# Graph layer on one core: the attribute chain moved two halves ahead, and the output finished in 25 chunks inside the loop

## What was changed

The first pass of each attribute chain moves by one half: `attr_hi` and `attr_mid` of the half two ahead run in the last two turns of a half, `attr_r` too, and `attr_lo` of the next half runs in its first turn. The queue of SyncE puts each transpose ahead of the loads of the half behind it. The output of a chunk of 125 consecutive nodes is formed inside the loop, one chunk in each unit, by a copy on ScalarE (`own_copy`), a copy on VectorE (`chunk`), two matmuls (`final`), one VectorE instruction (`finish`) and a store from ScalarE's queue; the last chunk comes after the loop. `x_sb` is loaded a second time in rows of chunks, and `hT` is laid out by node number. Blocks whose edges could still reach a chunk already finished are counted in the prologue (`early`, `n_early`) and the count is added to the one that turns on the slow path at the end.

```diff
@@ -28,7 +28,8 @@
 AGGW = SWEEPS * SWEEP
 NP = 125
 NC = N // NP
-NQ = NC // 5
+OWN_S, CHUNK_S, FINAL_S, STORE_S = 2, 4, 6, 7
+LIMS = -(-(BLOCKS + UNIT) // UNIT)
 CHUNKS = [(0, 9), (9, 17), (17, NC)]
 SHARES = [(5, 3, 1), (3, 4, 1), (4, 3, 1)]
 assert [sum(n) for n in SHARES] == [c1 - c0 for c0, c1 in CHUNKS]
@@ -84,7 +85,7 @@
     AX = mybir.AxisListType
     x_v = x.rearrange("(p c) f -> p c f", p=NP)
-    out_v = out.rearrange("(p c) f -> p c f", p=NP)
+    x_rows = x.rearrange("(c p) f -> p c f", p=NP)
     h_dram = nc.dram_tensor("h_rows", [N, D], fp32, kind="Internal").ap()
     h_v = h_dram.rearrange("(p c) f -> p c f", p=NP)
@@ -116,7 +117,8 @@
         stats = sb("stats", [NP, NC, 6])
         stat = sb("stat", [NP, 6, NC])
         h_part = sb("h_part", [NP, NC, NPARTS, D], bf16)
-        hT = sb("hT", [D + 2, NC, NP])
+        hT = sb("hT", [D + 2, N])
+        hT_v = hT[0:D, :].rearrange("d (p c) -> d c p", c=NC)
         aggT = sb("aggT", [D, AGGW])
         dst_sb = sb("dst_sb", [P, TPAD], i32)
@@ -126,7 +128,15 @@
         base_b = sb("base_b", [P, BPAD])
         base_i = sb("base_i", [1, BPAD], i32)
         outside = sb("outside", [P, 2])
+        lim_i = sb("lim_i", [1, LIMS * UNIT], i32)
+        lim = sb("lim", [1, LIMS * UNIT])
+        early = sb("early", [1, BLOCKS])
+        n_early = sb("n_early", [1, 1])
         misfits = sb("misfits", [1, 1], i32)
+
+        own_chunk = sb("own_chunk", [D + 2, NP])
+        agg_chunk = sb("agg_chunk", [D, NP])
+        fin_sb = sb("fin_sb", [NP, D])
         iota_i = sb("iota_i", [P, SWEEP], i32)
         iota_f = sb("iota_f", [P, SWEEP])
...
@@ -230,8 +242,7 @@
         ps_count = ps_g[peg_bank(1, 2)][0:1, 0:1]
-        ps_out = [ps_g[0], ps_g[1], ps_l1[0], ps_l1[1], ps_l2[0]]
-        assert len(ps_out) == NQ
+        ps_fin = ps_l2[(FINAL_S - 1) % 2][0:NP, BLOCK * D:(BLOCK + 1) * D]
         one_t = ps_l2[1][0:ED, 0:TILE]
@@ -245,11 +256,16 @@
                 sp.dma_start(x_sb[0:112, c0:c1], x_v[0:112, c0:c1]).then_inc(x_in[q], 16)
                 sp.dma_start(x_sb[112:NP, c0:c1], x_v[112:NP, c0:c1]).then_inc(x_in[q], 16)
-            def load_half(u, k):
+            def load_attr(u, k):
                 h = 2 * u + k
                 wait_count(sp, ar_done, h - 1)
                 sp.dma_start(nat[k][:, :, :], attr[h]).then_inc(nat_in[k], 16)
+
+            def load_half(u, k):
+
+                h = 2 * u + k
+                load_attr(u, k)
                 wait_count(sp, srcx_done, h - 1)
                 if not (known(u) and h == 0):
                     last_tiles = src_rows[bass.ds(h * HTILES + HTILES - PMAX, PMAX), :]
@@ -280,20 +296,26 @@
                     sp.wait_ge(part, q + 1)
                 sp.dma_start(h_v[0:112, c0:c1], h_sb[0:112, c0:c1]).then_inc(h_out, 16)
                 sp.dma_start(h_v[112:NP, c0:c1], h_sb[112:NP, c0:c1]).then_inc(h_out, 16)
+            sp.dma_start(x_sb[0:112, :], x_rows[0:112, :]).then_inc(row_io, 16)
+            sp.dma_start(x_sb[112:NP, :], x_rows[112:NP, :]).then_inc(row_io, 16)
             transpose(0, 0)
-            load_half(1, 0)
-            transpose(0, 1)
-            load_half(1, 1)
-            transpose(1, 0)
-            with sp.Fori(2, UNITS) as u:
-                load_half(u, 0)
-                transpose(u - 1, 1)
-                load_half(u, 1)
-                transpose(u, 0)
+            for k in range(2):
+                transpose(k, 1 - k)
+                load_half(1, k)
+            with sp.Fori(1, UNITS - 1) as u:
+                transpose(u, 1)
+                load_half(u + 1, 0)
+                transpose(u + 1, 0)
+                load_half(u + 1, 1)
+            transpose(UNITS - 1, 1)
             load_half(UNITS, 0)
-            transpose(UNITS - 1, 1)
+            load_attr(UNITS, 1)
             transpose(UNITS, 0)
-            with sp.If(flag_on(sp) > 0):
+            flag = flag_on(sp)
+            sp.wait_ge(fin_done, NC)
+            sp.dma_start(out[(NC - 1) * NP:NC * NP, :], fin_sb[:, :]).then_inc(row_io, 16)
+            sp.wait_ge(row_io, 32 + 16 * NC)
+            with sp.If(flag > 0):
                 def load_tile(t):
                     wait_count(sp, m_gather, 16 * t)
                     sp.dma_start(idx_one[:, :], src_rows[bass.ds(t, 1), :].rearrange("t p -> p t")
...
@@ -316,6 +338,7 @@
             pool.iota(diff[:, :], [[1, P]], base=0, channel_multiplier=-1).then_inc(iota_set, 1)
             pool.iota(first_i[:, :], [[1, 1]], base=0, channel_multiplier=NC).then_inc(iota_set, 1)
             pool.iota(iota_i[:, :], [[1, SWEEP]], base=0, channel_multiplier=0).then_inc(iota_set, 1)
+            pool.iota(lim_i[:, :], [[NP, LIMS], [0, UNIT]], base=-NP, channel_multiplier=0).then_inc(iota_set, 1)
             pool.memset(aggT[:, :], 0.0).then_inc(agg_zero, 1)
             def gather(u, k, tiles):
@@ -400,10 +423,20 @@
                 wait_count(act, l2_done, b - 1)
                 a.activation(r_sb[s % 2][0:D, :], ps_l1[s % 2][0:D, :], ACT.Relu).then_inc(relu_done, 1)
+            def own_copy(c):
+
+                act.wait_ge(l2_done, UNIT * c + FINAL_S)
+                a.copy(own_chunk[:, :], hT[:, bass.ds(c * NP, NP)]).then_inc(own_done, 1)
+
+            def store(c):
+
+                act.wait_ge(fin_done, c + 1)
+                act.dma_start(out[bass.ds(c * NP, NP), :], fin_sb[:, :]).then_inc(row_io, 16)
+
             def node_evacuate(i):
                 act.wait_ge(node_ps, i + 1)
                 n = min(4, NC - 4 * i)
-                a.copy(hT[0:D, 4 * i:4 * i + n, :],
+                a.copy(hT_v[:, 4 * i:4 * i + n, :],
                        ps_g[i % 2][0:D, 0:n * NP].rearrange("p (c n) -> p c n", c=n)).then_inc(node_sb, 1)
             def turn(u, s, last=False):
@@ -414,15 +447,20 @@
                 if early:
                     node_evacuate(2 * s)
                 relu(u, s)
-                if q == 0 and not last:
-                    attr_hi(*((u + 1, 0) if k else (u, 1)))
-                if q == 1 and not last:
-                    attr_mid(*((u + 1, 0) if k else (u, 1)))
+                if q == 2 and not last:
+                    attr_hi(u + 1, k)
+                if q == 3 and not last:
+                    attr_mid(u + 1, k)
                 if early and 2 * s + 1 < NODE_TASKS:
                     node_evacuate(2 * s + 1)
-
-            attr_hi(0, 0)
-            attr_mid(0, 0)
+                if s == OWN_S and not (known(u) and u == 0):
+                    own_copy(u - 1)
+                if s == STORE_S and not (known(u) and u == 0):
+                    store(u - 1)
+
+            for k in range(2):
+                attr_hi(0, k)
+                attr_mid(0, k)
             for s in range(UNIT):
                 if s == 1:
                     act.wait_ge(h_dve, len(CHUNKS))
@@ -432,11 +470,14 @@
                     act.wait_ge(hr_done, 1)
                     a.copy(h_part[:, :, 1], tmp_n[:, :, :]).then_inc(hmid_done, 1)
                 turn(0, s)
+            act.wait_ge(node_sb, NODE_TASKS)
+            act.wait_ge(own_rows, 1)
             with act.Fori(1, UNITS) as u:
                 for s in range(UNIT):
                     turn(u, s)
             for s in range(REST):
                 turn(UNITS, s, last=True)
+            own_copy(NC - 1)
             with act.If(flag_on(act) > 0):
                 def tile_step(t):
                     act.wait_ge(m_t, t + 1)
@@ -472,12 +513,12 @@
                                                ident[0:NP, 0:NP])
                 last.then_inc(node_ps, 1)
-            def own(q):
-
-
-                for c in range(5):
-                    mm(ps_out[q][0:NP, c * D:(c + 1) * D], hT[:, 5 * q + c, :], ws_sb[:, :],
-                       start=(c == 0), stop=False)
+            def final(c):
+
+                pe.wait_ge(own_done, c + 1)
+                mm(ps_fin, own_chunk[:, :], ws_sb[:, :], start=True, stop=False)
+                pe.wait_ge(chunk_done, c + 1)
+                mm(ps_fin, agg_chunk[:, :], wn_sb[:, :], start=False, stop=True).then_inc(fin_ps, 1)
             def layer1(u, s):
                 b = UNIT * u + s
@@ -494,6 +535,8 @@
                 if j == 0:
                     pe.wait_ge(relu_done, b + 1)
                     wait_count(pe, msg_done, b - 1)
+                    if s == FINAL_S - 1 and not (known(u) and u == 0):
+                        final(u - 1)
                 last = mm(ps_l2[s % 2][:, j * D:(j + 1) * D], r_sb[s % 2][:, j * TILE:(j + 1) * TILE],
                           w2_sb[:, :], start=True, stop=True)
                 if j == BLOCK - 1:
@@ -562,25 +605,18 @@
             with pe.Fori(1, UNITS) as u:
                 for s in range(UNIT):
                     turn(u, s)
-            pe.wait_ge(own_rows, 1)
             for s in range(REST):
                 turn(UNITS, s, last=True)
-                if s == 0:
-                    pe.wait_ge(evac_done, peg_before(UNITS, 0))
-                    own(0)
```

(111 more changed lines are left out.)

## What the kernel has to compute

```python
h = jnp.maximum(_layernorm(x, axis=-1), 0.0)            # x: 3125 x 96
# 103125 edges, sorted by dst; edge_attr: 103125 x 17
e = jax.nn.relu(edge_attr @ W1.T + b1)                  # layer 1: 17 -> 96
w = e @ W2.T + b2                                       # layer 2: 96 -> 96
msg = w * h[src]
agg = jax.ops.segment_sum(msg, dst, num_segments=3125)
out = x + jax.nn.relu(h @ Ws.T + bs + agg @ Wn.T + bn)
```

## The kernel as it stood

| | |
|---|---|
| measured, median of 3 runs | 904.74 us (896.45 to 906.4) |
| profiled execution, own time | 898.92 us |
| its span | 897.1 us |
| PE busy | 793.6 us (88%) |
| PEld busy | 711.6 us (79%) |
| DVE busy | 557.5 us (62%) |
| ACT busy | 216.9 us (24%) |
| POOL busy | 650.8 us (73%) |
| DMA | 80.64 MB, mean 90 GB/s |

### Profiler output for the unedited kernel

The page is one execution under the profiler, slowest core; times in us unless marked ns, Lnnn a source line. Parts: engine busy times, 40 slices in busy tenths (PEclk is TensorE's granted clock), DMA queues, the critical chain, the costliest instruction groups (busy, mean ns, idle before and its releaser), DMA issues.

```text
span 897.1 us, 22873 instructions
## 1 busy us (share of the span) xinstructions
PE 793.6 (88%) x7240; PEld 711.6 (79%) x7240; DVE 557.5 (62%) x2234; ACT 216.9 (24%) x328; POOL 650.8 (73%) x674
## 2 busy tenths in 40 slices
PE   0468899998999998999989989989989999999997
PEld 0367788887888887888878878878878888788787
DVE  7636667666565666666666666666666666666651
ACT  3411222222222222222222222222222222222210
POOL 4877777777777777777777777777777777777740
PEclk9979999999999999999999999999999999999995
DMA  5334435435335344344353353443443443533421
GB/s 157 69 79 93 100 77 104 90 76 110 83 77 116 77 96 97 78 102 90 78 109 84 76 116 78 87 105 78 95 97 76 102 90 78 113 79 77 100 48 55
DMA packets 150769, 80.64 MB, mean 90 GB/s; under 512 B 125931, under 2 KB 139334, under 8 KB 150756
## 3 DMA queue, kind: packets, MB, share of 16 engines
q1 hardware_dynamic: 129668, 48.05, 22.7%
q0 software_dynamic: 21088, 32.43, 18.6%
HBM read 51.29 MB, written 2.40 MB: 60 GB/s over the span
## 4 chain that ended last, share of the span: by engine, by line
PE 56%; DMA 30%; issue 4%; DVE 3%; DVEq 2%; POOL 2%; SPq 1%; ACT 0%; POOLq 0%
PE ps_g L524 30%; DMA stackT<-stack 29%; PE ps_l L497 14%; PE ps_ag L509 6%; PE ps_l L488 5%; DVE stack L687 2%; POOL gathered L326 2%; DVEq L740 2%; PE ps_l L608 1%; PE ps_l L479 1%; DMA x_sb<-x_in 1%; PE ps_g L608 1%; DMA gathered<-h_rows,idx 1%; DVE gathered L727 0%; DMA h_rows<-h_sb 0%
## 5 line engine op out<-in xcount | busy, mean ns | idle before, releaser
L326 POOL DMA_INDIRECT gathered<-h_rows,idx x659 | 642.4, 975 | 206.9 <-issue 190.1
L524 PE MATMUL ps_g<-h_part,pick 125*128 125x288 bf16 x3675 | 675.6, 287 | 0.0
L524 PEld LDWEIGHTS ps_g<-h_part,pick 125*128 125x128 bf16 x3675 | 358.0, 115 | 14.8
L719 DVE TENSOR_TENSOR msg<-ps_l,gathered 128x384 f32<-128x384 f32 x202 | 112.6, 557 | 304.6 <-PE ps_l L497 302.3
L497 PE MATMUL ps_l<-w_sb,relu 97*128 97x96 f32 x1616 | 290.7, 263 | 0.0
L497 PEld LDWEIGHTS ps_l<-w_sb,relu 97*128 97x128 f32 x1616 | 262.2, 191 | 24.4 <-issue 0.3
L708 DVE TENSOR_SCALAR pick<-srcx 125x384 bf16<-125x384 f16 x1250 | 261.9, 277 | 0.3
L509 PEld LDWEIGHTS ps_ag<-hot,msg 128*96 128x96 f32 x1616 | 229.8, 164 | 25.5 <-issue 4.0
L401 ACT ACTIVATE relu<-ps_l 96x512 f32<-96x512 f32 x202 | 119.9, 593 | 536.4 <-PE ps_l L488 536.3
L509 PE MATMUL ps_ag<-hot,msg 128*96 128x32 f32 x1616 | 223.9, 221 | 3.5 <-DVE aggT L747 3.5
L488 PE MATMUL ps_l<-stackT,w_s 122*96 122x512 bf16 x202 | 79.4, 393 | 69.0 <-DMA stackT<-stack 67.4
(11 more groups left out here) (69 smaller groups left out, 100.1 us busy)
## 6 DMA issues: line engine op xcount, KB each, us to landing
gathered<-h_rows,idx POOLq DMA_INDIRECT x659, 2.5
srcb<-src_rows SPq DMA_DIRECT2D x50, 187.5 KB
nat<-attr_half SPq DMA_DIRECT2D x51, 136.0 KB
out_rows<-h_sb SPq DMA_DIRECT2D x5, 234.4 KB
idx<-src_half SPq DMA_DIRECT2D x51, 8.0 KB
stackT<-stack SPq DMA_TRANSPOSE x51, 5.4
x_sb<-x_in SPq DMA_DIRECT2D x2, 336.0 KB
h_rows<-h_sb SPq DMA_DIRECT2D x2, 336.0 KB
```

Of the source, the lines that this page charges most:

```text
L326: pool.indirect_dma_start(g_sb[k][:, j, :], None, h_dram[:, :], bass.IndirectOffsetOnAxis(ap=idx_sb[k][:, j:j + 1], axis=0)).then_inc(gath ...
L524: last = mm(ps[:, 0:NPARTS * D], pick[k][:, c, at * TILE:(at + 1) * TILE], h_part[:, c].rearrange("p n f -> p (n f)"), start=(c == 0), sto ...
L719: v.tensor_tensor(msg[s % 2][:, :, :], ps_l2[s % 2][:, 0:BLOCK * D].rearrange("p (j f) -> p j f", j=BLOCK), g_sb[k][:, q * BLOCK:(q + 1) * ...
```

## Forecast, written ahead of the run

GpSimd's gathers were taken to bound the loop at 16.7 us a half: loop gain 0 to 2 us, tail 22.8 us less, prologue loss 1 to 2. Predicted 882 us from a median of 904.7, range 872 to 894.

## Measured

The edit saved 3.9% of the run time.

| | before | changed |
|---|---|---|
| median (4 runs each) | 905.35 us (896.45 to 906.4) | 869.08 us (867.51 to 870.1) |
| ratio | | 0.961, 95% interval 0.956 to 0.967 |
| profiled execution, own time | 898.92 us | 867.51 us |
| its span | 897.1 us | 865.6 us |

The account below looks back on a forecast made before the run.

Parts of the forecast that it names:

- the tail: After the last gather: one message, scatter, addition and chunk remain, ending at 874.3 us against 897.1, 22.8 us less.
- GpSimd's half costs 16.7 us whatever TensorE does: In the loop: 13 gathers a half keep GpSimd full, so an earlier attribute chain gains only 0 to 2 us.
- TensorE's waits for the attributes vanish and come back as others: In the loop: most of TensorE's 67.4 us of waits goes, nearly all returning as waits for gathered rows.
- The chunk work goes into slack: In the loop: 50 matmuls and 75 short copies and finishes fit into the slack left beside GpSimd's gathers.
- The prologue, allowed 1 to 2 us of loss: Before the loop: second load of x and longer chain may delay TensorE, then GpSimd at its fifth half.
- Late loads hold up the relu, the way to 945 us: In the loop: ScalarE waits for late loads, TensorE's half becomes about 18 us; slower by over 1% got 0.04.

## Afterwards

### Why the prediction was wrong

The direction and the tail were right; the time, 882 us with a range from 872 to 894, missed the 869.08 us measured. The step that failed is the one that held GpSimd's pace for fixed and so gave the loop 0 to 2 us; GpSimd's last gather started 8.4 us earlier instead.

The main cause of the gain is the output that left the tail, together with a TensorE that no longer arrives late at it. In the profiled pair (897.1 and 865.6 us) TensorE took 14.7 us from the start of the last two blocks to the end, for 30.1 before: 15.4 us. It began these two blocks 16.1 us earlier. Of that, 9.8 us were there by the fourth half of the run, where the attributes now come in time; 1.9 came by the thirteenth half, and 4.4 behind it, where the mean half is 16.37 us for 16.49.

Runs with one part alone bear this out. With only the attribute chain moved earlier, the kernel took 885.64 us for 900.51, a ratio of 0.983; of 12.1 us in its profiled pair 11.0 were there by the fourth half, and its halves in the loop stayed at 16.49 us. With only the output formed in chunks inside the loop it was slower, 915.65 us, a ratio of 1.019. With that same output and VectorE's last pass over the attributes (`attr_lo`) put at the head of its turn, it took 871.14 us for 896.59, a ratio of 0.970. So the chunks need a chain whose transpose does not stand behind their work, but not the whole earlier chain. The two together gave 0.961 (0.956 to 0.967); the intervals overlap (0.962 to 0.978 for the former), so what the rest of the earlier chain adds is not resolved.

- **The tail, forecast at 22.8 us less: right.** From the start of the last gather to the end of the span it took 33.4 us before and 10.3 after, 23.1 less. The forecast gave 10.6 after. With only the chain moved earlier the tail lost 8.9 us of this, as TensorE entered it 1.5 us behind the gathers instead of 10; the rest came with the output formed chunk by chunk.
- **GpSimd's half costs 16.7 us whatever TensorE does, so the loop gives 0 to 2 us: this step failed.** The last gather started 8.4 us earlier (855.3 for 863.65) although the first started 0.8 us later. Two errors are in it. First, 16.7 was the span of all gathers over their number, with the slow ones of the start; from the thirteenth half on GpSimd's half was 16.55 us before and 16.36 after. Second, its rate isn't its own. The gathers' busy time fell from 642.4 to 635.0 us, while the idle time before them hardly changed (206.9 and 205.9). Of the gathers behind 120 us 30 took 1.11 us or more before and 5 after, and what they took over the median of 0.944 us summed to 14.2 us before and 6.8 after (10.9 with only the chain moved earlier, 5.5 with the chunks and `attr_lo` at the head of its turn). In the trace of the kernel before, this excess is found where a burst of VectorE's picks starts from 0.5 us before to 0.75 us after the start of the gather (means of 20 to 110 ns), and next to nothing elsewhere. The changed kernel has no fewer gathers beside such a start, 223 for 180, but their mean excess is 31 ns for 78: 89 of them stand beside a burst of only 3 picks, which cost 2 ns, and the others met less too. Why the bursts fall so is not shown. With nearly all picks left out no gather took 1.11 us or more, though 4.1 us of small excess stayed, so the picks explain the long gathers and not all of the excess. The Trainium skill ("SBUF — State Buffer", "Who interferes with whom") says that VectorE's `tensor_scalar` can take a port pair that GpSimd shares, and that the second to issue is blocked for the whole instruction. The trace agrees as far as a gather beside a starting burst is longer. It does not settle how long a block lasts: in the kernel before a burst is 6 or 7 instructions in 1.3 us, the mean excess is at most about 0.1 us, and the 142 gathers that started more than 0.5 us into a burst were only 2 ns longer than the median.
- **The other missed microseconds lie in the base.** Of the 36.3 us between the two medians (905.35 and 869.08) the forecast had 22.8. The loop is 8.4 of the missing 13.5, the tail 0.3, and 4.8 are the difference between the medians and the profiled pair: the forecast took its difference from one profiled execution of 898.92 us and set it off from a median of 904.7. The kernel before spreads widely, 896.5 to 906.4 us, as do the kernel with only the chunks added (910.7 to 921.9) and the kernel before with one gather fewer in a half (881.0 to 892.2). The others spread by 2 to 4 us (the changed kernel 867.5 to 870.1). The change took that spread away too. TensorE's granted clock goes the same way in part: of seven more executions of the kernel before in one job, the two of 904.7 and 905.2 us had 0.970, and the three of 892.1 to 895.5 us had 0.982 to 0.985. Whether a clock at its lower level for longer is the cause isn't shown, as no trace of an execution near 905 us exists.
- **TensorE's waits for the attributes vanish and come back as others: right, but as which ones was wrong.** 67.4 us became 5.3. They did not come back mainly as waits for gathered rows (23.1 us on VectorE) but as 39.3 us of waits of TensorE for the picks. By its waits that handover is a pace of its own, right under that of the gathers: with one gather fewer in a half the changed loop took 16.26 us a half instead of 16.37, and the time fell by 10.2 us only. That it is the picks which set this pace was not shown by taking them out there.
- **The chunk work goes into slack: right for the whole change, wrong by itself.** With the old chain there was no slack. The transpose was issued 11.1 us into a half and its data was used 5.3 to 5.5 us later, which is the half of 16.4 to 16.6 us. The chunk's matmuls and `finish` stood ahead of that issue in each odd half, moved it to 11.9 us, and the half became 17.8. With `attr_lo` put ahead of the message and of the chunk's work in its turn, the odd half was 16.9 us and the even one 15.9.
- **The prologue, allowed 1 to 2 us of loss: gave a gain instead.** TensorE began the fourth half at 82.3 us, for 92.05 before. The kernel before waited 8.1 us there for the attributes of the second half, whose transpose stood in SyncE's queue behind a load of indices that waited for the first gathers; the granted clock from 44 to 62 us was 0.61, and 1.00 in the changed kernel. The allowed loss was real but small beside it: with only the chain moved earlier, and no second load of x, the fourth half began at 81.0 us. GpSimd's wait of 1.6 us for a message at 95.6 us is gone too.
- **Late loads hold up the relu, the way to 945 us: did not happen.** ScalarE did wait 71.6 us in 47 waits for the attributes two halves ahead, 1.5 us each, but the relus behind were in time: TensorE's second to fourth turns of a half stayed at 3.81 us, 4.25 where the chunk's matmuls are. The first turn, which holds the wait for the picks, took 4.6 us in even and 4.85 us in odd halves.

### What to carry to other kernels

Where a stage waits for a transfer, add up the offset in the stage at which the transfer is issued and its latency: if that sum is the length of the stage (here 11.1 + 5.3 to 5.5 us for 16.4 to 16.6), all that stands ahead of the issue is on the critical path, even on an idle engine, and new work may be moved there only once the transfer is issued from an earlier place. Judge two such edits together, since one can be a loss without the other. An engine without a wait still need not have a fixed rate; before it is used as a floor, look at how its instructions' times spread and over which stretch the rate was averaged. And before a gain is called one of the loop, compare when the same stage starts in both traces: 11.0 of the 12.1 us of the earlier chain were won before the fourth half, by one wait in the prologue and what followed it.

### What the runs showed of the hardware

- A gather of 128 rows took 0.94 us plus 0.30 us of issue on GpSimd, with hardly any wait in between. Where a burst of 6 or 7 VectorE comparisons started beside the gather's start it took up to 1.35 us in the kernel before. Beside a burst of 3 comparisons the mean excess was 2 ns (89 gathers of the changed kernel), beside one of 7 it was 82 ns there and 102 ns in the kernel before.
- The same transposing DMA (16 tiles) was used 4.9 to 5.1 us after its issue with 12 gathers a half, 5.3 to 5.5 with 13, and 5.9 where a store of 46.9 KB was issued 0.5 us behind it. That the gathers and the store are the reason was not shown by taking them away one by one.
- A DMA queue holds its order: with `attr_lo` done 2 to 3 us sooner the transpose was issued only 0.3 to 0.6 us sooner, as the load of indices ahead of it waited 558.7 us in all for gathered rows, for 302.8 before the edit.
- TensorE's granted clock was 0.61 from 44 to 62 us of the kernel before, where it had waited 8.1 us for attributes, and 1.00 in the same stretch of the changed kernel, where it had no such wait.
